# The separable convolution of eight images as 128-row products in column tiles

## The chip, the cores and the metric

One Trainium2 chip, eight cores, one image for each as its own; every core computes all eight images up to the last layer, since the quantisation takes its ranges over all of them. The time is that of the slowest core, in device microseconds (us). Before: 540.9 us, median of 3 runs (540.38 to 542.39).

## The reference

The part that the change touches is the key of the convolutional attention: nine taps along the 256 tokens of an image for each of 192 channels, then a product within each head of 16 channels, and a gate by the query.

```python
x = query.transpose(0, 2, 1)                       # query: the normalised tokens
dw = conv_general_dilated(x, dw_w, (1,), [(4, 4)], feature_group_count=d)      # 9 taps, channel by channel
dwg = dw.reshape(b, H, IPG, l)                     # H = 12 heads, IPG = 16
pw = einsum('bhil,hoi->bhol', dwg, pw_w).reshape(b, d, l) + pw_b[None, :, None]
ca = (pw.transpose(0, 2, 1) * query).reshape(b, l, H, IPG)
kern = einsum('blhi,hki->blhk', ca, ak_w) + ak_b   # then a softmax over the 9, as weights of a sliding window
```

## The kernel before

The channels lie in two chunks of 96 partitions, an image is 256 columns in a padded row of 264 (`qpad`). The eight images pass through an attention of 12 heads each, in one stream of 96 steps with 12 of lead and 15 of tail; the work of the next layer is hung on chosen steps (`hooks`), and what is left of it follows in a fixed order (`SLIDING`), each engine taking its own entries. For images 0 to 4 ScalarE multiplies six of the nine taps, GpSimd adds them up, and TensorE makes four products a chunk: three taps with merged weights, and the sum of the six. For images 5 to 7 TensorE makes nine products a chunk with merged weights, in three parts. The result in PSUM is gated by VectorE (`gate_query`), turned into kernel logits, a softmax, and weights of windows that are loaded from DRAM and summed on VectorE, GpSimd or TensorE.

Of the kernel before, what the change touches and what calls it, by code (L numbers as in the profile page):

```python
# [5 lines left out]
def conv_attn_hybrid_kernel(nc, A, out):  # L6
# [26 lines left out]
    SPREAD, SPREAD_BATCHES = 6, 5  # L33
# [20 lines left out]
    with ctx:  # L54
# [34 lines left out]
        pw_t = sb("pw_t", [CH, KC, CH])  # L89
        merged = sb("merged", [CH, KC, KW - SPREAD, CH])  # L90
        dw_sb = sb("dw_sb", [CH, KC, KW])
# [123 lines left out]
        taps = view(at, CH, [KC, SPREAD, S])  # L215
        qpad = view(at + KC * SPREAD * S, CH + 1, [KC, NB, SP_])
        catt = view(at + KC * SPREAD * S + SW, CH + 1, [KC, TOK])
# [7 lines left out]
        merged_all = view(q_at[0], CH, [KC, KW, CH])  # L225
# [60 lines left out]
        v_rows = dram("v_rows", (NB * SP_, C))  # L286

# [28 lines left out]
        sp_taps, sp_depth, sp_merged = sem("sp_taps"), sem("sp_depth"), sem("sp_merged")  # L316
# [34 lines left out]
        def after(eng, semaphore, count):  # L351

            if count > 0:
# [8 lines left out]
        TAPS_AT = 45  # L362
        NORM_AT, TURN_AT = (42, 54, 66, 78, 90, 98, 104), (43, 55, 67, 79, 91, 101)
        POINT_AT, GATE_AT = (64, 76, 88, 100, 109), (65, 77, 89, 101)
        PART_AT = (107,)
        TAP_ADDS = KC * SPREAD // 2 + 2 * KC
# [5 lines left out]
        MERGE_AT = (90,)  # L372
        CONV_PARTS = 3
        CONV_BANK, KERN_BANK, VALUES_BANK, FINAL_BANK = {4: 7, 5: 4, 6: 7, 7: 4}, 0, 1, 6

        SUMMED, SWAPPED = 3, range(4, 7)
        SLIDING = [("stats", 7), ("values", 4), ("part", (5, 1)), ("finish", 0), ("slide", 4), ("part", (5, 2)), ("gate", 4), ("turn", 6),
                   ("values", 5), ("slide", 5), ("part", (6, 0)), ("second", 2), ("norm", 7), ("gate", 5), ("turn", 7), ("finish", 1),
                   ("part", (6, 1)), ("slide", 6), ("kernels", 2), ("range", 2), ("part", (6, 2)), ("maxima", 2), ("round", 2), ("slide", 7),
                   ("exponents", 2), ("values", 6), ("weights", 2), ("second", 3), ("part", (7, 0)), ("range", 1), ("gate", 6), ("finish", 2),  # L380
                   ("part", (7, 1)), ("part", (7, 2)), ("slide", 9), ("slide", 8), ("second", 4), ("values", 7), ("sum", 6), ("gate", 7),
                   ("kernels", 3), ("final_norm", 0), ("final_norm", 1), ("finish", 3), ("maxima", 3), ("exponents", 3), ("sum", 8),
                   ("weights", 3), ("final", 0), ("slide", 11), ("final", 1), ("slide", 10), ("second", 5), ("final_norm", 2),
# [98 lines left out]
        loads.append((dw_sb[:, :, :], A["L2_attn_dw_w"].rearrange("(k p) a n -> p k (a n)", p=CH)))  # L482
# [54 lines left out]
        for kc in range(KC):  # L537
            prep.append((pw_blk[:, kc, :, :].rearrange("p n d -> p (n d)"), CH, CH, pw_t[:, kc, :]))
            prep.append((ak_blk[:, kc, :, :].rearrange("p n d -> p (n d)"), HC * KW, CH,
                         ak_bd[0:CH, kc, kc * HC * KW:(kc + 1) * HC * KW]))  # L540
            for oc in range(KC):
                prep.append((zc_raw[:, oc, kc * CH:(kc + 1) * CH], CH, CH, zc_t[:, kc, oc * CH:(oc + 1) * CH]))
                prep.append((pt_raw[:, oc, kc * CH:(kc + 1) * CH], CH, CH, pt_t[0:CH, kc, oc * CH:(oc + 1) * CH]))
        prep.append((rt_raw[:, 0:P], NE, P, rt_t[:, 0, :]))
        prep.append((rt_raw[:, P:C], NE, CR, rt_t[0:CR, 1, :]))
        N_PREP = len(prep)
# [218 lines left out]
        def _(pool):  # L765
# [97 lines left out]
            for kc in range(KC):  # L863
                for k in range(SPREAD, KW):
                    pool.tensor_scalar(merged[:, kc, k - SPREAD, :], pw_t[:, kc, :], dw_sb[:, kc, k:k + 1], None, ALU.mult)
# [16 lines left out]
            def add_taps(b):  # L882

                pool.wait_ge(sp_taps, b + 1)
                half, wide = SPREAD // 2, KC * SPREAD // 2
                for kc in range(KC):
                    for n in range(half):
                        pool.tensor_tensor(taps[:, kc, n, :], taps[:, kc, n, :], taps[:, kc, half + n, :], ALU.add).then_inc(sp_depth, 1)  # L888
                norm_power(b + 2)
                pool.wait_ge(sp_depth, TAP_ADDS * b + wide)  # L890
                for kc in range(KC):
                    pool.tensor_tensor(taps[:, kc, 0, :], taps[:, kc, 0, :], taps[:, kc, 1, :], ALU.add).then_inc(sp_depth, 1)
                pool.wait_ge(sp_depth, TAP_ADDS * b + wide + KC)
                for kc in range(KC):
                    pool.tensor_tensor(catt[0:CH, kc, b * S:(b + 1) * S], taps[:, kc, 0, :], taps[:, kc, 2, :], ALU.add).then_inc(sp_depth, 1)  # L895

            for b in range(SPREAD_BATCHES):
                add_taps(b)
# [75 lines left out]
        def _(pe):  # L974
# [151 lines left out]
            for n, (src, r, c, _) in enumerate(prep):  # L1126
                nc.tensor.transpose(ps[0:c, 2 + n // 4, n % 4 * P:n % 4 * P + r], src, ident[0:r, 0:r]).then_inc(front_tr, 1)

# [110 lines left out]
            def turn_norm(b):  # L1239
# [3 lines left out]
                after(pe, sp_ca, min(b - 1, 4))  # L1243
# [9 lines left out]
            def pointwise(b):  # L1253


                pe.wait_ge(sp_ones, 1)
                pe.wait_ge(sp_depth, TAP_ADDS * (b + 1))
                if b in CONV_BANK:
                    pe.wait_ge(att.mx_ready, NB * NH)
                else:  # L1260
                    pe.wait_ge(att.added, b + 4)
                    pe.wait_ge(ln2.ut_ready, ln2.first + b + 4)
                for kc in range(KC):
                    bank = ps[0:CH, CONV_BANK.get(b, 6), kc * S:(kc + 1) * S]
                    for k in range(SPREAD, KW):
                        nc.tensor.matmul(bank, merged[:, kc, k - SPREAD, :], qpad[0:CH, kc, b, k:k + S], start=k == SPREAD, stop=False)  # L1266
                    last = nc.tensor.matmul(bank, pw_t[:, kc, :], catt[0:CH, kc, b * S:(b + 1) * S], start=False, stop=True)
                last.then_inc(sp_conv, 1)

            def convolve(what):  # L1270

                b, part = what
                if part == 0:
                    pe.wait_ge(sp_merged, 1)
                    pe.wait_ge(ln2.ut_ready, ln2.first + b + 3)
                    if b == 5:
                        pe.wait_ge(att.o_copied, 3 * NB)
                    else:
                        pe.wait_ge(sp_ca, b - 1)
                steps = [(kc, k) for kc in range(KC) for k in range(KW)]  # L1280
                each = len(steps) // CONV_PARTS
                for kc, k in steps[part * each:(part + 1) * each]:
                    last = nc.tensor.matmul(ps[0:CH, CONV_BANK[b], kc * S:(kc + 1) * S], merged_all[:, kc, k, :],  # L1283
                                            qpad[0:CH, kc, b, k:k + S], start=k == 0, stop=k == KW - 1)
                if part == CONV_PARTS - 1:
                    last.then_inc(sp_conv, 1)
# [35 lines left out]
            def turn_weights(_):  # L1322
# [14 lines left out]
                for kc in range(KC):  # L1337
# [6 lines left out]
                      hooks((TURN_AT, turn_norm), (POINT_AT, pointwise), (KERN_AT, kernels), (VALUES_AT, conv_values),  # L1344
                            (PART_AT, lambda n: convolve((5, n)))))

# [12 lines left out]
            follow(turn=turn_norm, part=convolve, kernels=kernels, values=conv_values, sum=sum_window, final=final_turn,  # L1359
# [210 lines left out]
        def _(act):  # L1570
# [83 lines left out]
            for n, (_, r, c, dst) in enumerate(prep):  # L1654
                act.wait_ge(front_tr, 8 + min(n // 4 * 4 + 4, N_PREP))
                nc.scalar.activation(dst, ps[0:c, 2 + n // 4, n % 4 * P:n % 4 * P + r], ACT.Copy).then_inc(prep_ready, 1)
            group_apply(y_t, 1, range(HALF, NB))
# [93 lines left out]
            def multiply_taps(b, n):  # L1751

                if b >= SPREAD_BATCHES:
                    return
                if n == 0:
                    act.wait_ge(ln2.ut_ready, ln2.first + b + 3)
                    after(act, sp_depth, TAP_ADDS * b)
                for kc in range(KC):
                    last = nc.scalar.activation(taps[:, kc, n, :], qpad[0:CH, kc, b, n:n + S], ACT.Identity, scale=dw_sb[:, kc, n:n + 1])  # L1759
                if n == SPREAD - 1:  # L1760
                    last.then_inc(sp_taps, 1)
# [16 lines left out]
            def copy_sum(half):  # L1778

                b, tiles = half // 2, 1 + half % 2  # L1780
                if b == NB - 1 and tiles == 1:
# [8 lines left out]
                            *((TAPS_AT + n, lambda b, n=n: multiply_taps(b, n)) for n in range(SPREAD)),  # L1790
# [37 lines left out]
            follow(turn=copy_norm, exponents=kernel_exponents, values=copy_values, sum=copy_sum, round=round_w2, final_norm=final_norm,  # L1828
# [137 lines left out]
        def _(dve):  # L1966
# [352 lines left out]
            def merge_taps(_):  # L2319

                dve.wait_ge(att.st_ready, NH * 7)
                for kc in range(KC):
                    for k in range(KW):
# [414 lines left out]
```

## Time and profile before

| | before |
|---|---|
| time, median of 3 runs | 540.9 us |
| span of the profiled execution (core 5, the slowest) | 540.6 us |
| TensorE busy | 429.8 us, 80% |
| VectorE busy | 376.0 us, 70% |
| ScalarE busy | 239.7 us, 44% |
| GpSimd busy | 162.5 us, 30% |
| moved by DMA | 52.97 MB |

A record of TensorE is half of an fp32 product here: the 18 products of an image leave 36 records. The chain of waits is followed back from the last instruction; an engine's busy time counts for the end only where the chain goes through it. Between 300 and 317 us the last heads of the attention end, from 317 to about 392 us the sliding windows are worked off, and then the feed-forward layer starts.

### The profile page before, as it was taken

What the parts mean: (1) busy time and instruction counts of PE and PEld (TensorE: products, weight loads), DVE (VectorE), ACT (ScalarE), POOL (GpSimd) and SP (SyncE); (2) the same over time, 40 slices, a digit from 0 to 9 for tenths busy, and PEclk for the clock granted to TensorE, in tenths of its full rate; (3) what the DMA queues carried; (4) which work ended last, traced back from release to release, by engine and by line L of the source; (5) the groups of instructions that cost most, each with busy time, mean ns of one, the idle gap of its engine ahead of it and who ended that gap; (6) DMA issues with size and microseconds to landing.
All of it is one profiled execution on the core that took longest, in us unless ns stands there. A gap on an engine that the chain in (4) does not pass through costs nothing.

```text
span 540.6 us, 7538 instructions; the slowest of 8 cores (530.5 to 540.6 us)
## 1 busy us (share of the span) xinstructions
PE 429.8 (80%) x2545; PEld 312.8 (58%) x2545; DVE 376.0 (70%) x855; ACT 239.7 (44%) x494; POOL 162.5 (30%) x206
## 2 busy tenths in 40 slices
PE   3379899989898898899987879977528473885997
PEld 3243346459675666576775668877513162453896
DVE  4899735756486577867759888979377887873432
ACT  3445541143155356778666113142247690661331
POOL 5110111512024200532551975769411161000100
PEclk9656869788869699999997979999876867767799
DMA  5400004654856624550045358263005300600000
GB/s 131 104 5 1 0 0 129 209 171 144 270 172 207 180 68 129 148 149 3 2 127 148 123 159 285 82 212 133 0 1 160 74 0 5 173 0 2 0 2 16
DMA packets 36146, 52.97 MB, mean 98 GB/s; under 512 B 6374, under 2 KB 32060, under 8 KB 35084
## 3 DMA queue, kind: packets, MB, share of 16 engines
q1 hardware_dynamic: 34108, 48.95, 30.8%
q10 hardware_dynamic: 2000, 3.54, 2.1%
q8 instruction: 21, 0.34, 0.3%
q14 instruction: 17, 0.14, 0.1%
HBM read 37.42 MB, written 12.44 MB: 92 GB/s over the span
## 4 chain that ended last, share of the span: by engine, by line
PE 46%; DVE 23%; SPq 8%; POOL 7%; ACT 6%; issue 5%; DMA 4%; ACTq 0%; DVEq 0%; POOLq 0%
PE ps L1208 6%; PE ps L1283 4%; PE ps L1223 4%; PE ps L1554 3%; SPq L614 3%; PE ps L1544 3%; PE ps L1266 3%; PE ps L1049 2%; DVE arena L2510 2%; PE ps L1148 2%; PE ps L1306 2%; SPq L602 2%; SPq L626 2%; PE ps L1019 2%; PE ps L988 1%
## 5 line engine op out<-in xcount | busy, mean ns | idle before, releaser
L2007 DVE TENSOR_REDUCE nmx<-ps 128x2 f32<-128x512 f32 x96 | 63.3, 679 | 31.5 <-PE ps L988 31.1
L1578 ACT ACTIVATE arena<-ps 128x512 f32<-128x512 f32 x96 | 56.0, 588 | 51.4 <-PE ps L1006 50.8
L988 PE MATMUL ps<-k_slot,q_slot 112*128 112x256 f32 x192 | 46.8, 334 | 3.2 <-ACT arena L1714 1.9
L1006 PE MATMUL ps<-q_slot,k_slot 114*128 114x256 f32 x192 | 45.7, 324 | 3.8 <-DMA q_slot<-nmx_rows 2.9
L988 PEld LDWEIGHTS ps<-k_slot,q_slot 112*128 112x128 f32 x192 | 33.4, 213 | 12.2 <-issue 4.7
L888 POOL TENSOR_TENSOR arena<-arena 96x256 f32<-96x256 f32 x30 | 22.7, 790 | 54.1 <-ACT arena L1759 54.1
L1208 PE MATMUL ps<-arena,wqkv 96*96 96x512 f32 x64 | 37.1, 739 | 2.1 <-ACT arena L1649 2.1
L1006 PEld LDWEIGHTS ps<-q_slot,k_slot 114*128 114x128 f32 x192 | 32.4, 208 | 9.7 <-ACT arena L1578 4.8
L2371 DVE TENSOR_TENSOR arena<-arena 128x1728 f32<-128x1728 f32 x16 | 34.1, 2151 | 0.0
L1019 PE MATMUL ps<-arena 128*17 128x256 f32 x384 | 27.1, 402 | 0.0
L1759 ACT ACTIVATE arena<-arena,dw_sb 96x256 f32<-96x256 f32 x60 | 26.6, 498 | 0.3 <-POOL arena L895 0.3
L2703 DVE SCALAR_TENSOR_TENSOR res<-ps,arena,res 128x192 f32<-128x192 f32 x32 | 11.9, 413 | 20.3 <-PE ps L1554 20.3
L1319 PE MATMUL ps<-arena,ident 128*128 128x192 f32 x108 | 21.5, 361 | 5.3 <-DVE arena L2371 5.1
L1223 PE MATMUL ps<-arena,rel_bd 96*96 96x128 f32 x128 | 23.0, 352 | 2.5 <-DVE arena L2260 2.5
L813 POOL TENSOR_TENSOR gsm<-gsm,negh 96x8 f32<-96x8 f32 x4 | 7.0, 1742 | 58.4 <-DVE gsm L2116 58.4
L1208 PEld LDWEIGHTS ps<-arena,wqkv 96*96 96x96 f32 x64 | 12.2, 200 | 21.1 <-issue 20.5
L1283 PE MATMUL ps<-arena 96*96 96x256 f32 x108 | 24.3, 378 | 0.0
L1223 PEld LDWEIGHTS ps<-arena,rel_bd 96*96 96x96 f32 x128 | 20.0, 186 | 6.5 <-issue 4.2
L1319 PEld LDWEIGHTS ps<-arena,ident 128*128 128x128 f32 x108 | 20.2, 214 | 6.1 <-DVE arena L2371 6.0
L1049 PE MATMUL ps<-wproj,o_t_att 96*128 96x192 f32 (+1 forms) x64 | 15.0, 386 | 7.9 <-ACT o_t_att L1603 7.9
L1283 PEld LDWEIGHTS ps<-arena 96*96 96x96 f32 x108 | 17.4, 162 | 5.1
L909 POOL TENSOR_TENSOR arena<-arena 128x768 f32<-128x768 f32 x7 | 16.0, 2285 | 13.5 <-DVE arena L2371 13.3
(356 smaller groups left out, 1049.2 us busy)
## 6 DMA issues: line engine op xcount, KB each, us to landing
arena<-v_rows SPq DMA_DIRECT2D x16, 864.0 KB, 6.2
q_slot<-scr_q_top SPq DMA_DIRECT2D x12, 192.0 KB, 4.4
k_slot<-scr_k_top SPq DMA_DIRECT2D x12, 192.0 KB, 3.7
arena<-in_L_ffn_w_dram SPq DMA_DIRECT2D x1, 2304.0 KB, 13.1
q_slot<-arena SPq DMA_DIRECT2D x18, 96.0 KB, 2.7
res<-in_x_dram SPq DMA_DIRECT2D x4, 384.0 KB, 6.7
v_rows<-arena SPq DMA_DIRECT2D x8, 192.0 KB, 2.0
arena<-in_L_ffn_w_dram SPq DMA_DIRECT2D x1, 1536.0 KB, 8.2
```

Of the source, the lines that this page charges most:

```text
L988: last = nc.tensor.matmul(ps[:, SCORE_BANKS[j % 3], st * S:(st + 1) * S], q[0:-2, st * P:(st + 1) * P], k[0:-2, :], start=True, stop=True)
L1006: last = nc.tensor.matmul(ps[:, 2 + i % 2, tt * S:(tt + 1) * S], k[:, tt * P:(tt + 1) * P], q[:, :], start=True, stop=True)
L1019: last = nc.tensor.matmul(ps[32 * n:32 * n + V1_WIDE, 4, 0:S], values(i // NH, tt, i % NH), probs[:, i % 8, tt * S:(tt + 1) * S], start=tt ...
L1049: last = nc.tensor.matmul(ps[:, 6, st * C:(st + 1) * C], o_t_att[0:rows(kc), kc, st * P:(st + 1) * P], w_out[0:rows(kc), kc, :], start=kc ...
L1208: last = nc.tensor.matmul(ps[0:CH, bank, :], wqkv[0:CH, k, at:at + CH], xn[0:CH, k, n * BLK:(n + 1) * BLK], start=k == 0, stop=k == KC - 1)
L1223: last = nc.tensor.matmul(o, rel_bd[:, int(what == "rw"), i:i + IMG, :].rearrange("p k n -> p (k n)"), rhs, start=True, stop=True)
L1283: last = nc.tensor.matmul(ps[0:CH, CONV_BANK[b], kc * S:(kc + 1) * S], merged_all[:, kc, k, :], qpad[0:CH, kc, b, k:k + S], start=k == 0, ...
L1319: nc.tensor.matmul(bank, ident[:, :], windows[half % 4][:, k, :], start=k == 0, stop=False)
L1578: nc.scalar.activation(probs[:, i % 8, :], ps[:, 2 + i % 2, :], ACT.Exp).then_inc(a.p_ready, 1)
L1759: last = nc.scalar.activation(taps[:, kc, n, :], qpad[0:CH, kc, b, n:n + S], ACT.Identity, scale=dw_sb[:, kc, n:n + 1])
L2007: vec.tensor_reduce(mine, ps[:, SCORE_BANKS[j % 3], :].rearrange("p (t s) -> p t s", s=S), AX, ALU.max, negate=True).then_inc(a.mx_ready, 1)
L2371: vec.tensor_tensor(by_head, by_head, kern[:, half, :, :].rearrange("p h k -> p k h").unsqueeze(3).to_broadcast([P, KW, NH, D]), ALU.mult) ...
```

## The change

The nine taps are taken in three groups. 128 rows of a product are now 4 shifts x 32 channels: row group n holds the same 32 channels as the padded row moved by n columns. One product with its window at column 0 gives taps 0 to 3, one at column 4 gives taps 4 to 7, and one at column 5, with weights that are zero in all but the last row group, gives tap 8. A chunk of 96 channels is three such blocks of 32 outputs, which write three column tiles of the same bank. All eight images take this way: 3 groups x 6 blocks = 18 products of 128 x 32 with 256 columns. The shifted rows come by DMA: six stores of 32 x 264 to `x_cols` in DRAM, and one load of 128 partitions x 1,581 words, both issued by ScalarE. The multiplies of ScalarE, the sums of GpSimd, VectorE's merging of the weights and the parts (`PART_AT`) are gone. Two hooks move: the products of an image stand 12 steps earlier than before, and so does the gate.

```diff
-    SPREAD, SPREAD_BATCHES = 6, 5
+    SHIFTS, QUAD = 4, 32
+    TAP_AT = (0, 4, 5)
...
-        POINT_AT, GATE_AT = (64, 76, 88, 100, 109), (65, 77, 89, 101)
-        PART_AT = (107,)
+        STORE_COLS, LOAD_COLS = 1, 4
+        POINT_AT, GATE_AT = (52, 64, 76, 88, 100, 109), (53, 65, 77, 89, 101)
...
+            for u in range(C // QUAD):
+                kc, t = divmod(u, CH // QUAD)
+                mine = slice(t * QUAD, (t + 1) * QUAD)
+                for n in range(SHIFTS):
+                    last = nc.tensor.matmul(ps[n * QUAD:(n + 1) * QUAD, REP_BANK, u * QUAD:(u + 1) * QUAD],
+                                            pw_blk[:, kc, :, :].rearrange("p n d -> p (n d)")[:, mine], ident[0:CH, mine],
+                                            start=True, stop=True, tile_position=(0, n * QUAD))
...
-                for kc in range(KC):
-                    bank = ps[0:CH, CONV_BANK.get(b, 6), kc * S:(kc + 1) * S]
-                    for k in range(SPREAD, KW):
-                        nc.tensor.matmul(bank, merged[:, kc, k - SPREAD, :], qpad[0:CH, kc, b, k:k + S], start=k == SPREAD, stop=False)
-                    last = nc.tensor.matmul(bank, pw_t[:, kc, :], catt[0:CH, kc, b * S:(b + 1) * S], start=False, stop=True)
...
-                for kc, k in steps[part * each:(part + 1) * each]:
-                    last = nc.tensor.matmul(ps[0:CH, CONV_BANK[b], kc * S:(kc + 1) * S], merged_all[:, kc, k, :],
-                                            qpad[0:CH, kc, b, k:k + S], start=k == 0, stop=k == KW - 1)
...
+                pe.wait_ge(cols_loaded[b % 2], 16 * (b // 2 + 1))
...
+                for kc in range(KC):
+                    for g, at in enumerate(TAP_AT):
+                        for t in range(CH // QUAD):
+                            u = kc * CH // QUAD + t
+                            last = nc.tensor.matmul(ps[t * QUAD:(t + 1) * QUAD, CONV_BANK.get(b, 6), kc * S:(kc + 1) * S], conv_w[:, g, u, :],
+                                                    shifted[b % 2][:, u, at:at + S], start=g == 0, stop=g == len(TAP_AT) - 1,
+                                                    tile_position=(0, t * QUAD))
...
+            def store_columns(b):
+
+                act.wait_ge(ln2.ut_ready, ln2.first + b + 3)
                 for kc in range(KC):
-                    last = nc.scalar.activation(taps[:, kc, n, :], qpad[0:CH, kc, b, n:n + S], ACT.Identity, scale=dw_sb[:, kc, n:n + 1])
-                if n == SPREAD - 1:
-                    last.then_inc(sp_taps, 1)
+                    for t in range(CH // QUAD):
+                        act.dma_start(bass.AP(x_cols.tensor, b * C * SP_ + (kc * (CH // QUAD) + t) * SP_, [[C // QUAD * SP_, QUAD], [1, SP_]]),
+                                      qpad[t * QUAD:(t + 1) * QUAD, kc, b, :]).then_inc(cols_stored, 16)
+
+            def load_columns(b):
+
+                act.wait_ge(cols_stored, 16 * C // QUAD * (b + 1))
+                after(act, sp_conv, b - 1)
+                width = C // QUAD * SP_ - SHIFTS + 1
+                act.dma_start(shifted[b % 2][:, :, :].rearrange("p u s -> p (u s)")[:, 0:width],
+                              bass.AP(x_cols.tensor, b * C * SP_, [[1, SHIFTS], [C // QUAD * SP_, QUAD], [1, width]]))\
+                   .then_inc(cols_loaded[b % 2], 16)
...
-            def merge_taps(_):
-
-                dve.wait_ge(att.st_ready, NH * 7)
-                for kc in range(KC):
-                    for k in range(KW):
-                        last = vec.tensor_scalar(merged_all[:, kc, k, :], pw_t[:, kc, :], dw_sb[:, kc, k:k + 1], None, ALU.mult)
-                last.then_inc(sp_merged, 1)
```

The order behind the attention is written anew. Its beginning, before and after:

```diff
-        SLIDING = [("stats", 7), ("values", 4), ("part", (5, 1)), ("finish", 0), ("slide", 4), ("part", (5, 2)), ("gate", 4), ("turn", 6),
-                   ("values", 5), ("slide", 5), ("part", (6, 0)), ("second", 2), ("norm", 7), ("gate", 5), ("turn", 7), ("finish", 1),
-                   ("part", (6, 1)), ("slide", 6), ("kernels", 2), ("range", 2), ("part", (6, 2)), ("maxima", 2), ("round", 2), ("slide", 7),
...
+        SLIDING = [("stats", 7), ("values", 4), ("finish", 0), ("slide", 4), ("turn", 6), ("columns", 6), ("gate", 5), ("values", 5),
+                   ("spread", 6), ("slide", 5), ("second", 2), ("norm", 7), ("turn", 7), ("columns", 7), ("finish", 1), ("point", 6),
+                   ("spread", 7), ("slide", 6), ("kernels", 2), ("gate", 6), ("range", 2), ("maxima", 2), ("round", 2), ("slide", 7),
+                   ("point", 7), ("exponents", 2), ("values", 6), ("weights", 2), ("second", 3), ("gate", 7), ("range", 1), ("finish", 2),
+                   ("kernels", 3), ("slide", 9), ("maxima", 3), ("slide", 8), ("exponents", 3), ("second", 4), ("values", 7), ("sum", 6),
...
```

## Rows read from the trace of the kernel before

**Rows 1.** Chain of waits behind the attention: start us, us, engine, tile, line, records.

```profile
322.69 5.18 PE ps L1283 x24
...
340.91 7.78 PE ps L1283 x36
```

**Rows 2.** The page: three of the costliest groups, and the window loads.

```profile
L1019 PE MATMUL ps<-arena 128*17 128x256 f32 x384 | 27.1, 402 | 0.0
L1759 ACT ACTIVATE arena<-arena,dw_sb 96x256 f32<-96x256 f32 x60 | 26.6, 498 | 0.3 <-POOL arena L895 0.3
...
L1283 PE MATMUL ps<-arena 96*96 96x256 f32 x108 | 24.3, 378 | 0.0
...
arena<-v_rows SPq DMA_DIRECT2D x16, 864.0 KB, 6.2
```

**Rows 3.** Busy time by engine in two stretches behind the attention.

```profile
core 5: us, PE busy (x) PEld busy (x) DVE busy (x) ACT busy (x) POOL busy (x), PEclk, DMA share, GB/s
...
317.00:337.00 20.00, 20.00 (x105) 16.14 (x104) 17.41 (x33) 4.32 (x8) 12.40 (x15) 0.95 0.62 202
337.00:355.00 18.00, 18.00 (x102) 15.48 (x101) 14.81 (x23) 3.59 (x10) 12.82 (x13) 1.00 0.22 75
```

More of the change, by code:

```diff
@@ L88, in conv_attn_hybrid_kernel @@
         rel_bd = sb("rel_bd", [CH, 2, REL, HC])
-        pw_t = sb("pw_t", [CH, KC, CH])
-        merged = sb("merged", [CH, KC, KW - SPREAD, CH])
-        dw_sb = sb("dw_sb", [CH, KC, KW])
+        pw_rep = sb("pw_rep", [P, C // QUAD, QUAD])
+        conv_w = sb("conv_w", [P, len(TAP_AT), C // QUAD, QUAD])
+        dw_rep = sb("dw_rep", [P, C // QUAD, KW])
         pw_b = sb("pw_b", [CH, KC])
@@ L214, in conv_attn_hybrid_kernel @@
         at = q_at[2] + SW + NT * NH * (KW + 2)
-        taps = view(at, CH, [KC, SPREAD, S])
-        qpad = view(at + KC * SPREAD * S, CH + 1, [KC, NB, SP_])
-        catt = view(at + KC * SPREAD * S + SW, CH + 1, [KC, TOK])
+        SHIFTED = SP_ - SHIFTS + 1
+        XS = C // QUAD * SP_
+        shifted = [view(at + i * XS, P, [C // QUAD, SP_]) for i in range(2)]
+        qpad = view(at + 2 * XS, CH + 1, [KC, NB, SP_])
+        catt = view(at + 2 * XS + SW, CH + 1, [KC, TOK])
         WIN = KW * C
@@ L224, in conv_attn_hybrid_kernel @@
         at = q_at[2] + SW
-        merged_all = view(q_at[0], CH, [KC, KW, CH])
         kern = view(at, P, [NT, NH, KW])
@@ L286, in conv_attn_hybrid_kernel @@
         v_rows = dram("v_rows", (NB * SP_, C))
+        x_cols = dram("x_cols", (NB, C * SP_))
         x_loaded = [sem(f"x_loaded{half}") for half in range(2)]
@@ L315, in conv_attn_hybrid_kernel @@
         v_loaded = [sem(f"v_loaded{i}") for i in range(4)]
-        sp_taps, sp_depth, sp_merged = sem("sp_taps"), sem("sp_depth"), sem("sp_merged")
+        cols_stored = sem("cols_stored")
+        cols_loaded = [sem(f"cols_loaded{i}") for i in range(2)]
         W1_BANKS = (1, 7, 6)
@@ L360, in conv_attn_hybrid_kernel @@
         TAIL = 15
-        TAPS_AT = 45
+        STORE_COLS, LOAD_COLS = 1, 4
         NORM_AT, TURN_AT = (42, 54, 66, 78, 90, 98, 104), (43, 55, 67, 79, 91, 101)
-        POINT_AT, GATE_AT = (64, 76, 88, 100, 109), (65, 77, 89, 101)
-        PART_AT = (107,)
-        TAP_ADDS = KC * SPREAD // 2 + 2 * KC
+        POINT_AT, GATE_AT = (52, 64, 76, 88, 100, 109), (53, 65, 77, 89, 101)
         LAST_STEP = NB * NH + TAIL
@@ L371, in conv_attn_hybrid_kernel @@
         HALVES_AT = (92, 95, 101, 104)
-        MERGE_AT = (90,)
-        CONV_PARTS = 3
-        CONV_BANK, KERN_BANK, VALUES_BANK, FINAL_BANK = {4: 7, 5: 4, 6: 7, 7: 4}, 0, 1, 6
+        CONV_BANK, KERN_BANK, VALUES_BANK, FINAL_BANK = {5: 7, 6: 4, 7: 7}, 0, 1, 6
         SUMMED, SWAPPED = 3, range(4, 7)
-        SLIDING = [("stats", 7), ("values", 4), ("part", (5, 1)), ("finish", 0), ("slide", 4), ("part", (5, 2)), ("gate", 4), ("turn", 6),
-                   ("values", 5), ("slide", 5), ("part", (6, 0)), ("second", 2), ("norm", 7), ("gate", 5), ("turn", 7), ("finish", 1),
-                   ("part", (6, 1)), ("slide", 6), ("kernels", 2), ("range", 2), ("part", (6, 2)), ("maxima", 2), ("round", 2), ("slide", 7),
[L380 to L383, printed above, removed]
+        SLIDING = [("stats", 7), ("values", 4), ("finish", 0), ("slide", 4), ("turn", 6), ("columns", 6), ("gate", 5), ("values", 5),
[3 more added lines that the diff above has]
+                   ("kernels", 3), ("slide", 9), ("maxima", 3), ("slide", 8), ("exponents", 3), ("second", 4), ("values", 7), ("sum", 6),
+                   ("weights", 3), ("final_norm", 0), ("final_norm", 1), ("finish", 3), ("sum", 8),
+                   ("final", 0), ("slide", 11), ("final", 1), ("slide", 10), ("second", 5), ("final_norm", 2),
                    ("final_norm", 3), ("finish", 4), ("sum", 10), ("extremes", 0), ("extremes", 1), ("slide", 13), ("final", 2), ("final", 3),
@@ L481, in conv_attn_hybrid_kernel @@
         loads.append((rt_raw[:, :], A["L3_ffn_router_w"]))
-        loads.append((dw_sb[:, :, :], A["L2_attn_dw_w"].rearrange("(k p) a n -> p k (a n)", p=CH)))
+        for n in range(SHIFTS):
+            loads.append((dw_rep[n * QUAD:(n + 1) * QUAD, :, 0:KW - n],
+                          dap("L2_attn_dw_w", n, [[KW, QUAD], [QUAD * KW, C // QUAD], [1, KW - n]])))
         loads.append((pw_b[:, :], vec_chunks("L2_attn_pw_b", 0, KC)))
@@ L537, in conv_attn_hybrid_kernel @@
         for kc in range(KC):
-            prep.append((pw_blk[:, kc, :, :].rearrange("p n d -> p (n d)"), CH, CH, pw_t[:, kc, :]))
             prep.append((ak_blk[:, kc, :, :].rearrange("p n d -> p (n d)"), HC * KW, CH,
@@ L545, in conv_attn_hybrid_kernel @@
         prep.append((rt_raw[:, P:C], NE, CR, rt_t[0:CR, 1, :]))
-        N_PREP = len(prep)
+        N_PREP = len(prep) + 1
+        REP_BANK = 7
         V_UNITS = NT // 2
@@ L860, in norm_powers @@
                     pool.tensor_tensor(rstd[:, tiles], veps[:, tiles], negh[:, 0:2], ALU.pow).then_inc(ln.rstd_ready, 1)
-            for kc in range(KC):
-                for k in range(SPREAD, KW):
-                    pool.tensor_scalar(merged[:, kc, k - SPREAD, :], pw_t[:, kc, :], dw_sb[:, kc, k:k + 1], None, ALU.mult)
+            pool.wait_ge(prep_ready, N_PREP)
+            for g, k in enumerate(TAP_AT[:2]):
+                step(pool.tensor_tensor(conv_w[:, g, :, :], pw_rep[:, :, :], dw_rep[:, :, k:k + 1].to_broadcast([P, C // QUAD, QUAD]), ALU.mult))
+            step(pool.memset(conv_w[:, 2, :, :], 0.0))
+            last_quad = slice(P - QUAD, P)
+            step(pool.tensor_tensor(conv_w[last_quad, 2, :, :], pw_rep[last_quad, :, :],
+                                    dw_rep[last_quad, :, TAP_AT[2]:TAP_AT[2] + 1].to_broadcast([QUAD, C // QUAD, QUAD]), ALU.mult))
             pool.wait_ge(v_padded, 16 * 2)
@@ L881, in _ @@
             norm_power(1)
-            def add_taps(b):
-                pool.wait_ge(sp_taps, b + 1)
-                half, wide = SPREAD // 2, KC * SPREAD // 2
-                for kc in range(KC):
[L887 to L898, printed above, removed]
+            for b in range(2, NB - 1):
+                norm_power(b)
             def sum_values(half):
@@ L1127, in _ @@
                 nc.tensor.transpose(ps[0:c, 2 + n // 4, n % 4 * P:n % 4 * P + r], src, ident[0:r, 0:r]).then_inc(front_tr, 1)
+            for u in range(C // QUAD):
+                kc, t = divmod(u, CH // QUAD)
+                mine = slice(t * QUAD, (t + 1) * QUAD)
+                for n in range(SHIFTS):
+                    last = nc.tensor.matmul(ps[n * QUAD:(n + 1) * QUAD, REP_BANK, u * QUAD:(u + 1) * QUAD],
+                                            pw_blk[:, kc, :, :].rearrange("p n d -> p (n d)")[:, mine], ident[0:CH, mine],
+                                            start=True, stop=True, tile_position=(0, n * QUAD))
+            last.then_inc(front_tr, 1)
             group_means(1)
@@ L1242, in turn_norm @@
                 pe.wait_ge(ln2.u_ready, b + 1)
-                after(pe, sp_ca, min(b - 1, 4))
+                after(pe, sp_ca, min(b, 5))
                 pe.wait_ge(ln2.ut_ready, ln2.first + b + 2)
@@ L1251, in turn_norm, with convolve @@
                 last.then_inc(ln2.tr_ready, 1)
-            def pointwise(b):
+            def convolve(b):
                 pe.wait_ge(sp_ones, 1)
-                pe.wait_ge(sp_depth, TAP_ADDS * (b + 1))
-                if b in CONV_BANK:
+                pe.wait_ge(cols_loaded[b % 2], 16 * (b // 2 + 1))
+                if b not in CONV_BANK:
+                    pe.wait_ge(att.added, b + 3)
+                    pe.wait_ge(ln2.ut_ready, ln2.first + b + 3)
+                elif CONV_BANK[b] == 4:
+                    pe.wait_ge(att.o_copied, 3 * NB)
+                else:
@@ L1259, in pointwise @@
                     pe.wait_ge(att.mx_ready, NB * NH)
-                else:
-                    pe.wait_ge(att.added, b + 4)
-                    pe.wait_ge(ln2.ut_ready, ln2.first + b + 4)
+                    pe.wait_ge(sp_ca, b - 1)
                 for kc in range(KC):
-                    bank = ps[0:CH, CONV_BANK.get(b, 6), kc * S:(kc + 1) * S]
-                    for k in range(SPREAD, KW):
-                        nc.tensor.matmul(bank, merged[:, kc, k - SPREAD, :], qpad[0:CH, kc, b, k:k + S], start=k == SPREAD, stop=False)
-                    last = nc.tensor.matmul(bank, pw_t[:, kc, :], catt[0:CH, kc, b * S:(b + 1) * S], start=False, stop=True)
@@ L1268, in pointwise @@
-                last.then_inc(sp_conv, 1)
[L1270 to L1281, printed above, removed]
-                for kc, k in steps[part * each:(part + 1) * each]:
-                    last = nc.tensor.matmul(ps[0:CH, CONV_BANK[b], kc * S:(kc + 1) * S], merged_all[:, kc, k, :],
-                                            qpad[0:CH, kc, b, k:k + S], start=k == 0, stop=k == KW - 1)
-                if part == CONV_PARTS - 1:
-                    last.then_inc(sp_conv, 1)
+                    for g, at in enumerate(TAP_AT):
[4 more added lines that the diff above has]
+                                                    tile_position=(0, t * QUAD))
@@ L1343, in _ @@
                       lambda b, tt, h: v1[:, 2 * b + tt, h, :], prob_t, wproj, slot_loaded,
-                      hooks((TURN_AT, turn_norm), (POINT_AT, pointwise), (KERN_AT, kernels), (VALUES_AT, conv_values),
-                            (PART_AT, lambda n: convolve((5, n)))))
+                      hooks((TURN_AT, turn_norm), (POINT_AT, convolve), (KERN_AT, kernels), (VALUES_AT, conv_values)))
             def final_turn(b):
@@ L1357, in final_turn @@
                 last.then_inc(ln2f.tr_ready, 1)
-            follow(turn=turn_norm, part=convolve, kernels=kernels, values=conv_values, sum=sum_window, final=final_turn,
+            follow(turn=turn_norm, point=convolve, kernels=kernels, values=conv_values, sum=sum_window, final=final_turn,
                    quantise=turn_weights)
@@ L1654, in _ @@
             for n, (_, r, c, dst) in enumerate(prep):
-                act.wait_ge(front_tr, 8 + min(n // 4 * 4 + 4, N_PREP))
+                act.wait_ge(front_tr, 8 + min(n // 4 * 4 + 4, len(prep)))
                 nc.scalar.activation(dst, ps[0:c, 2 + n // 4, n % 4 * P:n % 4 * P + r], ACT.Copy).then_inc(prep_ready, 1)
+            act.wait_ge(front_tr, 8 + N_PREP)
+            nc.scalar.activation(pw_rep[:, :, :].rearrange("p u o -> p (u o)"), ps[:, REP_BANK, 0:C], ACT.Copy).then_inc(prep_ready, 1)
             group_apply(y_t, 1, range(HALF, NB))
@@ L1749, in copy_norm @@
                                      ACT.Copy).then_inc(ln2.ut_ready, 1)
[L1751 to L1757, printed above, removed]
-                for kc in range(KC):
-                    last = nc.scalar.activation(taps[:, kc, n, :], qpad[0:CH, kc, b, n:n + S], ACT.Identity, scale=dw_sb[:, kc, n:n + 1])
-                if n == SPREAD - 1:
-                    last.then_inc(sp_taps, 1)
+            def store_columns(b):
+                act.wait_ge(ln2.ut_ready, ln2.first + b + 3)
+                for kc in range(KC):
+                    for t in range(CH // QUAD):
[8 more added lines that the diff above has]
+                   .then_inc(cols_loaded[b % 2], 16)
             def kernel_exponents(nb):
@@ L1789, in _ @@
                       hooks((tuple(i + 1 for i in TURN_AT), copy_norm),
-                            *((TAPS_AT + n, lambda b, n=n: multiply_taps(b, n)) for n in range(SPREAD)),
+                            (tuple(i + 1 + STORE_COLS for i in TURN_AT), store_columns),
+                            (tuple(i + 1 + LOAD_COLS for i in TURN_AT), load_columns),
                             (EXPONENTS_AT, kernel_exponents), (tuple(i + 1 for i in VALUES_AT), copy_values)))
@@ L1826, in copy_weights @@
                 nc.scalar.activation(f_s2row.rearrange("p (k c) -> p k c", k=KC), ps[:, 2:4, 2 * C:2 * C + CH], ACT.Copy).then_inc(f_w2t_ready, 1)
-            follow(turn=copy_norm, exponents=kernel_exponents, values=copy_values, sum=copy_sum, round=round_w2, final_norm=final_norm,
+            follow(turn=copy_norm, columns=store_columns, spread=load_columns, exponents=kernel_exponents, values=copy_values, sum=copy_sum, round=round_w2, final_norm=final_norm,
                    final=final_copy, copy=copy_weights)
@@ L2317, in gate_query @@
                 last.then_inc(sp_ca, 1)
-            def merge_taps(_):
-                dve.wait_ge(att.st_ready, NH * 7)
-                for kc in range(KC):
-                    for k in range(KW):
-                        last = vec.tensor_scalar(merged_all[:, kc, k, :], pw_t[:, kc, :], dw_sb[:, kc, k:k + 1], None, ALU.mult)
-                last.then_inc(sp_merged, 1)
             def kernel_maxima(nb):
@@ L2415, in _ @@
             attention(att, 0, NB, hooks((29, norm_variances), (HALVES_AT, weigh_values), (NORM_AT, norm_batch), (GATE_AT, gate_query),
-                                        (MAXIMA_AT, kernel_maxima), (WEIGHTS_AT, kernel_softmax), (MERGE_AT, merge_taps)))
+                                        (MAXIMA_AT, kernel_maxima), (WEIGHTS_AT, kernel_softmax)))
             follow(slide=weigh_values, stats=last_statistics, norm=norm_batch, gate=gate_query, maxima=kernel_maxima,
```

## The prediction

> The change acts in two places. While the attention runs, TensorE is the engine that is nearly full, and the convolution of images 0 to 4 is a hook between its heads. Behind it, from 317 to 355 us, TensorE has no gap at all, and the chain runs through its whole-tap products: 5.18 us for 24 records, later 7.78 us for 36 [rows 1]. So there the 54 products of images 5 to 7 are paid in full: 108 records, 24.3 us [rows 2].
>
> New price: 18 products an image, three side by side in column tiles. The kernel has such products already, four side by side: 384 records, 48 groups of four, 27.1 us, so 0.565 us a group [rows 2]. Six groups an image make 3.4 us, 10.2 us for three images, against 24.3: TensorE is freed of 14.1 us. For images 0 to 4 it is even: eight products at 0.43 us are 3.5 us, the new ones 3.4.
>
> Not all of that reaches the end. In the same stretch VectorE is busy 17.41 of 20 and 14.81 of 18 us [rows 3]; its idle time, 2.6 + 3.2 = 5.8 us, is about what a faster TensorE can take out before VectorE, with its sliding windows, bounds the stage. I add 3 us, an estimate, for the 18 VectorE products of weights that go and for the work taken off ScalarE (26.6 us, 60 records [rows 2]) and GpSimd, which let the last heads finish earlier. I take off 2 us for the new waits: every image's columns go to DRAM and come back as some 810 KB, and a window load of 864 KB takes 6.2 us to land [rows 2], while only four heads lie between the load and the products. For images 0 and 1 that load meets those of later queries and keys. Sum: 5.8 + 3 - 2 = about 7 us off 540.9, 534 us.
>
> The strongest way to the other side: the column loads land late for most images, TensorE and the load of the row maxima behind them in ScalarE's queue wait 2 to 3 us for each of eight, and the end comes out at 548 us.
>
> I expect 534 us, with a range of 525 to 542; chances 0.76 faster, 0.12 within 0.5%, 0.12 slower.

## The result and the profile after

| | before | after |
|---|---|---|
| time, median of 4 runs | 540.64 us | 643.96 us |
| ratio to before | | 1.1909 (1.1842 to 1.1976) |
| span of the profiled execution | 540.6 us | 642.8 us (core 3) |
| TensorE busy | 429.8 us, 80% | 423.9 us, 66% |
| VectorE busy | 376.0 us, 70% | 362.8 us, 56% |
| ScalarE busy | 239.7 us, 44% | 216.9 us, 34% |
| GpSimd busy | 162.5 us, 30% | 125.5 us, 20% |
| moved by DMA | 52.97 MB | 61.11 MB |

The kernel became 103 us slower, and no engine has more to do: all four are busy for less time than before. So the loss is waiting. From the first projection of the attention to the last it took 129.5 us before and 202.4 us now, and from there to the first product of the feed-forward layer 93.7 us before and 126.5 us now: some 73 us were lost in the attention and 33 us behind it.

First the page of the kernel after: the groups that answer to [rows 2], with the DMA issues. Behind the bar stand the busy time, the mean of one record, the idle time of the engine ahead of the group, and what ended most of it.

```profile
L1269 PE MATMUL ps<-arena,conv_w 128*32 128x256 f32 x288 | 38.8, 586 | 99.5 <-issue 99.5
...
L1010 PE MATMUL ps<-arena 128*17 128x256 f32 x384 | 27.7, 410 | 0.0
...
arena<-v_rows SPq DMA_DIRECT2D x16, 864.0 KB, 6.1
arena<-x_cols ACTq DMA_DIRECT2D x8, 790.5 KB
...
x_cols<-arena ACTq DMA_DIRECT2D x48, 33.0 KB, 1.6
```

One line holds nearly the whole loss: TensorE stood idle 99.5 us just before the new products. "Issue" is no cause but the lack of one: no instruction of another engine ended that wait. The only wait at that place which is not for an engine is the one for the column load, whose landing time the page does not give.

The list of waits for TensorE gives the number of times (us in all, times, longest):

```profile
PE ps L1269 <- issue: 99.5, 8, 19.6
PE ps L1040 <- ACT o_t_att L1588: 10.5, 6, 5.2
```

Eight times, once for each image, 12.4 us on average. The chain of waits of after, which answers to [rows 1], shows the first of these waits (image 0) and the longest (image 6): start, us, what.

```profile
219.38 15.78 issue
235.16 5.34 PE ps L1269 x36
...
408.77 19.60 issue
428.37 4.32 PE ps L1269 x36
```

The timeline of image 1 in the kernel after shows what happens between:

```profile
246.57 3.52 ACTq L1743 DMA_DIRECT2D x_cols<-arena  x6
...
250.19 1.08 ACT L1563 ACTIVATE arena<-ps 128x512 f32<-128x512 f32 x2 [3.17 <-issue]
250.94 0.77 PE L997 MATMUL ps<-q_slot,k_slot 114*128 114x256 f32 x2 [2.09 <-ACT arena L1563]
...
253.21 0.59 ACTq L1751 DMA_DIRECT2D arena<-x_cols  x1
253.91 0.60 ACT L1563 ACTIVATE arena<-ps 128x512 f32<-128x512 f32 x1 [1.27 <-DMA x_cols<-arena]
...
271.06 2.36 PE L1269 MATMUL ps<-arena,conv_w 128*32 128x256 f32 x15 [11.88 <-issue]
```

Two things are to be seen. ScalarE issues the six stores for 3.52 us, and its next exponentials come after 3.17 us of idle time, so TensorE waits 2.09 us for them. Then the load is issued at 253.21, and the products start at 271.06: 17.9 us for 790 KB, where a window load of 864 KB takes 6.1 us to land.

Why so long is told by the windows, busy time by engine with the granted clock, the DMA share and GB/s. These stretches of the kernel after lie inside the loads of images 1, 2 and 7, with hardly another transfer in flight:

```profile
259.00:271.00 12.00, 0.18 (x2) 0.00 (x0) 1.95 (x8) 1.22 (x4) 0.00 (x0) 0.58 0.25 69
290.00:300.00 10.00, 0.86 (x8) 0.66 (x6) 2.46 (x8) 1.49 (x4) 0.00 (x0) 0.75 0.22 64
432.00:444.00 12.00, 2.65 (x28) 1.99 (x19) 8.31 (x14) 2.93 (x5) 4.68 (x5) 0.76 0.22 61
```

A DMA share of 0.25 is what four of 16 engines at full work would give. The transfer is alone, and yet it runs at 61 to 69 GB/s.

The stage behind the attention, which answers to [rows 3], now lies at 391 to 449 us and is full of holes:

```profile
391.00:411.00 20.00, 8.70 (x60) 5.68 (x60) 11.62 (x17) 1.58 (x3) 8.68 (x11) 0.67 0.35 107
411.00:429.00 18.00, 0.63 (x6) 0.45 (x9) 1.17 (x1) 0.59 (x1) 2.24 (x3) 0.50 0.50 188
429.00:449.00 20.00, 10.09 (x87) 5.88 (x79) 8.31 (x14) 2.93 (x5) 4.81 (x5) 0.68 0.16 41
```

### The profile page after: what moved, and what is told of

Same layout as the page of the kernel before. It is cut to its first block, busy times and chain, and to the rows that moved or that the text cites. A ratio compares the mean times of both kernels' runs of the same rounds, so it can differ in the third digit from the quotient of the medians.

```text
span 642.8 us, 7764 instructions; the slowest of 8 cores (627.4 to 642.8 us)
## 1 busy us (share of the span) xinstructions
PE 423.9 (66%) x2691; PEld 299.1 (47%) x2691; DVE 362.8 (56%) x837; ACT 216.9 (34%) x433; POOL 125.5 (20%) x154
## 2 busy tenths in 40 slices
DMA packets 40131, 61.11 MB, mean 95 GB/s; under 512 B 7798, under 2 KB 35020, under 8 KB 39068
## 4 chain that ended last, share of the span: by engine, by line
PE 40%; issue 19%; DVE 19%; POOL 6%; SPq 5%; ACT 4%; DMA 4%; ACTq 2%; DVEq 0%; POOLq 0%
PE ps L1269 6%; PE ps L1207 5%; PE ps L1222 3%; PE ps L1539 3%; SPq L616 3%; PE ps L1529 2%; PE ps L1040 2%; DMA q_slot<-nmx_rows 2%; PE ps L997 2%; ACTq L1743 2%; PE ps L1010 2%; DVE arena L2495 2%; PE ps L979 2%; PE ps L1147 2%; SPq L628 1%
## 5 line engine op out<-in xcount | busy, mean ns | idle before, releaser
L1269 PE MATMUL ps<-arena,conv_w 128*32 128x256 f32 x288 | 38.8, 586 | 99.5 <-issue 99.5
L1269 PEld LDWEIGHTS ps<-arena,conv_w 128*32 128x32 f32 x288 | 18.4, 163 | 116.9 <-issue 116.0
L2307 DVE SCALAR_TENSOR_TENSOR arena<-ps,pw_b,arena 96x256 f32<-96x256 f32 x16 | 7.0, 474 | 68.6 <-PE ps L1269 68.6
L883 POOL TENSOR_TENSOR rstd<-veps,negh 128x2 f32<-128x2 f32 x8 | 7.4, 919 | 175.2 <-DVE veps L2292 175.2
L2356 DVE TENSOR_TENSOR arena<-arena 128x1728 f32<-128x1728 f32 x16 | 31.6, 1989 | 0.9 <-DMA arena<-v_rows 0.9
L1040 PE MATMUL ps<-wproj,o_t_att 96*128 96x192 f32 (+1 forms) x64 | 16.4, 413 | 10.5 <-ACT o_t_att L1588 10.5
L1539 PE MATMUL ps<-arena 128*128 128x192 f32 x96 | 19.6, 341 | 0.7 <-DVE res L2688 0.6
```

The lines of the kernel that those rows point to most:

```text
L1040: last = nc.tensor.matmul(ps[:, 6, st * C:(st + 1) * C], o_t_att[0:rows(kc), kc, st * P:(st + 1) * P], w_out[0:rows(kc), kc, :], start=kc ...
L1269: last = nc.tensor.matmul(ps[t * QUAD:(t + 1) * QUAD, CONV_BANK.get(b, 6), kc * S:(kc + 1) * S], conv_w[:, g, u, :], shifted[b % 2][:, u, ...
L1539: last = nc.tensor.matmul(ps[:, 4 + e % 2, t * C:(t + 1) * C], m_hb[:, m % 4, t * P:(t + 1) * P], m_w2[:, m, :], start=m == ch[0], stop=m ...
L2356: vec.tensor_tensor(by_head, by_head, kern[:, half, :, :].rearrange("p h k -> p k h").unsqueeze(3).to_broadcast([P, KW, NH, D]), ALU.mult) ...
```

## The experiments

The theory from the two traces: the load's access is 4 shifts x 32 channels x 1,581 words, its first dimension is 4 long, and so only four DMA engines carry it. Rivals: source rows that start one to three words off are slow; the mere volume; the size of a single DMA; ScalarE's queue; or the products and the new order themselves.

### Four loads, one for each shift

```diff
-                act.dma_start(shifted[b % 2][:, :, :]...[:, 0:width],
-                              bass.AP(x_cols.tensor, b * C * SP_, [[1, SHIFTS], [C // QUAD * SP_, QUAD], [1, width]]))
+                for n in range(SHIFTS):
+                    act.dma_start(shifted[b % 2][n * QUAD:(n + 1) * QUAD, :, :]...[:, 0:width],
+                                  bass.AP(x_cols.tensor, b * C * SP_ + n, [[C // QUAD * SP_, QUAD], [1, width]]))
...
```

> Edit: the one load of an image's shifted columns (source order 4 shifts, 32 channels, 1,581 words) becomes four loads, one for each shift, of 32 partitions each; the bytes, the rows, the shifts and the place in the program stay. Theory (few DMA engines): in the changed kernel the 128 packets of one load are in flight 3.5 at a time on average and take 11 to 18 us, where the 128 packets of a window load run 13 at a time and take 3 us, because the first dimension of the access is 4 long; with 32 rows in that place the packets spread, the burst falls to 3 to 5 us, TensorE's 99.5 us of waiting ahead of the products nearly vanish, and the kernel takes 535 to 555 us. Rival 1 (rows that start a word off, or the sheer volume of 6.5 MB more): shifts and bytes are the same, so the kernel stays at 630 to 645 us. Rival 2 (ScalarE's queue is the cost): three more issues of 0.6 us an image, so the kernel gets slower, 650 us or more.

Measured: 582.28 us, 1.077 of before (1.0682 to 1.0858). 62 us of the 103 are back, far below what both rivals allow; but the kernel is 27 us above the upper end of what the theory expected. TensorE's wait ahead of the products fell from 99.5 to 33.5 us. The rest has several sources, and the chain of waits of this run shows one that the edit itself brought in, for image 0 (start, us, what):

```profile
213.98 3.98 ACTq L1752
217.99 2.01 ACTq L1752
...
222.41 6.64 issue
229.05 5.14 PE ps L1269 x36
```

The third of the four issues held ScalarE for 3.98 us and the fourth for 2.01 us, while the loads of the next queries and keys, issued by SyncE, were under way. So this edit spreads the load and burdens ScalarE at the same time, and it is no clean test of the first dimension.

### One load, all rows unshifted

```diff
-                              bass.AP(x_cols.tensor, b * C * SP_, [[1, SHIFTS], [C // QUAD * SP_, QUAD], [1, width]]))
+                              bass.AP(x_cols.tensor, b * C * SP_, [[0, SHIFTS], [C // QUAD * SP_, QUAD], [1, width]]))
```

> Edit: the one load of the changed kernel keeps its form of 4 x 32 rows, but the shift is 0 for all four, so that all the rows start where the store put them; the convolution is not computed rightly. Theory (few DMA engines, by the first dimension of 4): nothing changes, 635 to 650 us, the packets again 3 to 4 at a time. Rival (source rows off by 1 to 3 words are slow to read): the load gets as fast as a window load, 3 to 5 us, and the kernel takes 535 to 580 us.

Measured: 648.31 us in one run, 0.7% above the changed kernel and nowhere near the 535 to 580 us of the rival. The load of image 2, alone in flight, in the windows of this run:

```profile
291.00:300.00 9.00, 0.00 (x0) 0.00 (x0) 1.77 (x7) 1.00 (x4) 0.00 (x0) 0.76 0.23 68
```

Again 0.23 of the DMA engines and 68 GB/s. Rows that start off by a word or three cost nothing that shows here.

### Channels first, shifts within

```diff
-                              bass.AP(x_cols.tensor, b * C * SP_, [[1, SHIFTS], [C // QUAD * SP_, QUAD], [1, width]]))
+                              bass.AP(x_cols.tensor, b * C * SP_, [[C // QUAD * SP_, QUAD], [1, SHIFTS], [1, width]]))
```

> Edit: still one load an image, with the same 128 rows of 1,581 words from the same places, the same shifts and the same landing area; only the order of the first two dimensions of the source is changed, 32 channels first and the 4 shifts within. Row 4q + n instead of row 32n + q then takes channel q moved by n, so the products work on rows in another order and the keys are not the reference's. Theory (the length of the first dimension sets how many DMA engines take part): the packets run 12 to 14 at a time, a burst takes 3 to 6 us where the table is free, and the kernel takes 565 to 585 us, at or a little under the 582 us with four loads, since ScalarE issues one load and not four. Rival (it was the size of one single DMA, 790 KB behind one instruction, that four loads broke up): 630 to 650 us, packets 3 to 4 at a time.

Measured: 572.64 us, 1.0595 of before (1.0493 to 1.0696). Two words changed places, the same bytes come from the same places in one DMA, and 71 us are gone: that is the clean test. (The rows meet the weights of other channels, so this kernel only prices the load; its keys are others.) From the packet records, the time from an image's first to last packet (128 packets of 6,324 bytes) and how many were in flight on average, that is the sum of the packets' times over that time:

```
image                           0     1     2     3     4     5     6     7
changed kernel, us           14.4  13.9  12.0  12.3  18.4  13.5  11.2  13.4
               in flight      3.5   3.5   3.8   3.7   2.9   3.7   3.6   3.7
unshifted rows, us           14.7  13.0  12.4  12.8  19.6  12.3  10.4  11.6
               in flight      3.1   3.7   3.8   3.5   2.8   3.6   3.8   3.9
channels first, us            8.2   3.6   2.5   3.4   4.6   2.6   3.6   3.4
               in flight      5.1  10.9  13.3  12.3   7.0  13.9   8.7  12.0
```

The windows say the same of image 1, and the page of this run now has a landing time too, 6.5 us:

```profile
249.00:253.00 4.00, 0.38 (x6) 0.33 (x9) 1.59 (x6) 0.78 (x3) 0.00 (x0) 1.00 0.69 217
...
arena<-x_cols ACTq DMA_DIRECT2D x8, 790.5 KB, 6.5
```

(The second line is the page's, section on DMA issues.) 217 GB/s in place of 69.

TensorE's wait ahead of the products fell from 99.5 to 29.0 us, by 70.5 us, nearly the whole difference between the two kernels. What is left of it falls on four images, and the longest wait is that of image 6, behind the attention. The list of waits, and image 6 in the timeline:

```profile
PE ps L1269 <- issue: 29.0, 4, 13.7
...
342.48 4.08 ACTq L1743 DMA_DIRECT2D x_cols<-arena  x6
...
352.90 0.52 ACTq L1751 DMA_DIRECT2D arena<-x_cols  x1
...
361.84 4.91 PE L1269 MATMUL ps<-arena,conv_w 128*32 128x256 f32 x36 [13.67 <-issue]
```

From the first store to the products 19.4 us pass, of which the load's packets take 3.6 us.

### No way over DRAM at all

Both the six stores and the load of each image are out, with ScalarE's wait between them. The two buffers are filled once from the input:

```diff
+            sp.wait_ge(att.loaded[2], 16 * FIRST_LOADS[2])
+            for i in range(2):
+                width = C // QUAD * SP_
+                sp.dma_start(shifted[i].rearrange("p u s -> p (u s)"), dap("x", i * 512, [[width, P], [1, width]])).then_inc(cols_loaded[i], 16)
...
-                pe.wait_ge(cols_loaded[b % 2], 16 * (b // 2 + 1))
+                pe.wait_ge(cols_loaded[b % 2], 16)
...
```

> Edit: the changed kernel without the way over DRAM, neither the six stores nor the load of any image, nor ScalarE's wait for the stores; the two buffers of shifted columns are filled once from the input x by the load queue, well ahead of image 0, so the products stand where they stood but work on other data than the queries, and the keys are not the reference's. It prices all the rest of the change. Theory (the whole loss hangs on the way over DRAM, and the forecast of TensorE's saving was sound): 528 to 539 us, 1.008 or less of the kernel before turned to 0.975 to 0.997 of it, and 18 products of an image take 2.7 to 3.0 us at the full clock. Rival (the products in column tiles, or the new order of the work behind the attention, are themselves slower, since the changed kernel shows 5.3 us for an image): 545 to 560 us.

Measured: 537.53 us, 0.9927 of before (0.9886 to 0.9969). The products are no cause of the loss. Their group on the page, and two images in the chain of waits:

```profile
L1273 PE MATMUL ps<-arena,conv_w 128*32 128x256 f32 x288 | 25.7, 423 | 0.0
```

```profile
223.55 2.72 PE ps L1273 x36
...
326.97 4.44 PE ps L1273 x36
```

All eight images took 25.7 us, where the same group cost 38.8 us in the changed kernel. The first of the two rows is image 0, while the attention keeps TensorE going, the second is image 6, behind the attention. The windows of this run show the granted clock of the first, then the stage that answers to [rows 3], which holds the second; the last line is the changed kernel's, for its 5.34 us of image 0:

```profile
223.50:226.20 2.70, 2.70 (x37) 1.36 (x36) 1.82 (x8) 1.09 (x4) 0.00 (x0) 1.00 0.90 207
...
314.00:334.00 20.00, 15.75 (x125) 9.60 (x127) 17.53 (x31) 2.17 (x4) 11.38 (x13) 0.76 0.59 188
334.00:352.00 18.00, 14.63 (x81) 13.28 (x76) 16.51 (x24) 4.31 (x8) 12.54 (x11) 0.72 0.22 78
...
235.16:240.50 5.34, 5.33 (x37) 2.47 (x37) 0.00 (x0) 0.00 (x0) 0.00 (x0) 0.51 0.00 0
```

TensorE is no longer full there (15.75 of 20 and 14.63 of 18 us), its granted clock is 0.76 and 0.72 where it was 0.95 and 1.00, and VectorE is still idle for 2.5 + 1.5 us. Just behind these 38 us VectorE stands 4.53 us for one of its window loads; in the kernel before, the same group (line 2371 there) shows no idle time:

```profile
360.32 1.96 DVE L2352 TENSOR_TENSOR arena<-arena 128x1728 f32<-128x1728 f32 x1 [4.53 <-DMA arena<-v_rows]
```

Two marks tell how the stage behind the attention fared: the last projection of the attention, and the first product of the feed-forward layer (the first of the two times at the end of its line). The kernel before, then this run:

```profile
313.95 2.92 PE L1049 MATMUL ps<-wproj,o_t_att 96*128 96x192 f32 x8 [4.33 <-ACT o_t_att L1603]
...
L1390 PE MATMUL ps<-arena x48: 376/379/634, 407.6 to 423.2; 96*128 96x512 bf16 x48
...
311.24 2.93 PE L1044 MATMUL ps<-wproj,o_t_att 96*128 96x192 f32 x8 [5.27 <-ACT o_t_att L1592]
...
L1379 PE MATMUL ps<-arena x48: 377/379/634, 402.3 to 417.8; 96*128 96x512 bf16 x48
```

The attention ends 2.7 us earlier, and the stage between the marks takes 91.1 us in place of 93.7.

### The stores alone

As the last, but with the six stores and ScalarE's wait for them back in their places.

> Edit: as the one without the way over DRAM, but with the six stores of every image and with ScalarE's wait for their landing back in their places; only the loads per image are gone, so again the keys are not the reference's. It splits what is left in the kernel with four loads (582 us) between ScalarE held up by stores and TensorE waiting for loads. Theory A (ScalarE held up: 3.5 us of issues an image, then up to 4 us until the stores have landed, while exponentials stand behind them in its order): 15 to 35 us above the one without the trip. Theory B (only the loads count): within 5 us of it.

Measured: 555.11 us, 1.0284 of before (1.0239 to 1.033), 17.6 us above the kernel without the trip, inside the range of theory A, ScalarE held up. Its chain of waits agrees: 4% of the 553.7 us run through the issues of the stores and 3% through their landing. Its timeline in this run, first for image 1, then for image 5 at the end of the attention:

```profile
234.45 2.67 ACTq L1747 DMA_DIRECT2D x_cols<-arena  x6
...
237.96 0.47 PE L1001 MATMUL ps<-q_slot,k_slot 114*128 114x256 f32 x2 [1.23 <-ACT arena L1567]
...
322.12 0.56 ACT L1760 ACTIVATE arena<-arena 128x432 f32<-128x432 f32 x1 [10.79 <-DMA x_cols<-arena]
322.59 0.58 ACT L1592 ACTIVATE o_t_att<-ps 96x512 f32<-96x512 f32 x1
...
323.22 2.93 PE L1044 MATMUL ps<-wproj,o_t_att 96*128 96x192 f32 x8 [10.15 <-ACT o_t_att L1592]
```

For image 1 the issues take 2.67 us and cost TensorE 1.23 us. For image 5 ScalarE executed nothing for 10.79 us: its six issues, begun at 311.36, took 3.90 us of them, and the rest was the wait for their landing. The copy of the attention's output stood behind that wait, and TensorE waited 10.15 us for the copy. But in the run without the trip TensorE already waited 5.27 us at this place, and the twelve heads before it took 24.0 us here and 21.7 us there. So this place is 2.4 us of the loss. The rest is spread: the last five of the eight images took 1.1 to 2.8 us longer each, the attention from its first projection to its last 134.2 us in place of 124.2.

Put in a row, by the ratios, each step times 540.6 us:

| kernel | ratio to before | step |
|---|---|---|
| no way over DRAM | 0.9927 | -3.9 us |
| + six stores an image, with ScalarE's wait | 1.0284 | +19 us (17.6 by the medians) |
| + one load an image, channels first | 1.0595 | +17 us |
| the same load, its 4 shifts first: the change | 1.1909 | +71 us |

## Why the prediction was wrong

The forecast was 534 us with a range of 525 to 542; the kernel took 643.96 us against 540.64.

**The main cause.** Each image's shifted columns come back from DRAM in one DMA whose source is written as 4 shifts, then 32 channels, then 1,581 words. With 4 as the first dimension only about four of the 16 DMA engines' worth of work is in flight: the packets run 3 to 4 at a time and take 11 to 18 us, at 61 to 69 GB/s where the load is alone. In the attention four heads lie between its issue and the products that need it. That is about 6 us, an estimate from the kernel without the trips, where twelve heads take about 17 us. So TensorE stood idle 99.5 us in eight waits. With nothing but the two first dimensions exchanged, same bytes, same places, one DMA, the kernel took 572.64 us, 71 us less, and the eight waits shrank to four of 29.0 us together. With the rows unshifted but 4 still first it stayed at 648.31 us, so it is not the odd start of the rows.

The Trainium skill has a rule for this, in "DMA: Bandwidth & Descriptors", section "Why a DMA increments its semaphore by 16 and not by 1": a DMA runs on the largest number of engines, up to 16, that divides the slowest dimension of both access patterns. By that rule the load has 4 engines and with channels first 16; the traces agree, with 2.9 to 3.8 packets in flight against 11 to 14 in five of the eight images (5 to 9 in the other three).

**The step that failed: the price of the new waits.** The forecast took off 2 us for them, because a window load of 864 KB lands in 6.2 us and the column load has about as many bytes. The bytes were right, the shape was not looked at. The window load is read with 128 as its first dimension, the column load with 4. Measured, the waits ahead of the products alone were 99.5 us. The forecast's worst case had the right symptom, late column loads, but at 2 to 3 us for each image; it was 12.4 us, and the reason, the shape of the load, stands nowhere in the forecast.

**A second term put at nothing: what the stores cost ScalarE.** The forecast had no price for six stores an image that ScalarE issues itself, nor for its wait until they land, nor for the exponentials that stand behind both in its order; its worst case names only the load of the row maxima that is queued behind. With stores and that wait but no loads the kernel took 555.11 us, against 537.53 us with neither: 17.6 us. The cost is spread: ScalarE spent 2.7 to 4.0 us an image on the issues, and the last five images each took 1.1 to 2.8 us longer. The longest stop of ScalarE at the stores was 10.79 us, 3.90 of them issuing and the rest waiting for the landing. How the 17.6 us divide between issuing and waiting was not tested. Even with the quick load, channels first, the change loses: 1.0595 of before.

**The price of the products was sound.** Forecast 3.4 us an image, from a group of four column tiles; measured without the trips 25.7 us for eight images, 3.2 us each, and 2.72 us for an image at a granted clock of 1.00. The 5.34 us that the changed kernel shows are no price of the products: TensorE had stood idle for 15.78 us before them, and the granted clock of the products' stretch, 235.16 to 240.50 us, was 0.51, the level of 1.2 GHz instead of 2.4.

**The gain was half the size.** Apart from the waits the forecast had 8.8 us (5.8 of VectorE's idle time behind the attention and 3 for the work taken off). Without any trip over DRAM the kernel gained 3.9 us (0.9927). The saving of about 14 us of TensorE was real (busy 429.8 us before, 415.8 without the trips), and the attention ended 2.7 us earlier, near the 3 us forecast. The term of 5.8 us fell short: the stage from there to the feed-forward layer became only 2.6 us shorter, 91.1 us in place of 93.7. (These are one trace each, on different cores, whose attentions begin 2.6 us apart, so the 2.7 us are rough.) VectorE stayed idle for 4.0 of 38 us where it had been idle for 5.8. Just behind them it stood 4.5 us for one of its own window loads (they landed in 8.0 us in the median, 6.2 before), where the group showed no idle time before; and TensorE, no longer full, got a granted clock of 0.76 and 0.72 in place of 0.95 and 1.00, and took 4.44 us for the products of image 6 there, at 0.62. How the shortfall divides between these two was not tested.

What remains open: the 17 us of the load with channels first are measured as one term. TensorE still waited ahead of the products of four images, 29.0 us in all: 8.1, 3.9 and 3.4 us in the attention, 13.7 us for image 6 behind it. The longest burst is that of image 0, 8.2 us with 5.1 packets in flight, while the loads of later queries and keys run. For image 6 the burst took only 3.6 us, but the load was issued 10.4 us after the first store. How much of the term is the collision, how much the stores that come late before the load, and how much the short lead was not tried.

## What to carry to other kernels

Price a DMA by its shape and not by its bytes: look at the first dimension of both sides, and compare with a transfer of a similar one (with 32 first the column load landed in 6.5 us, the window load with 128 in 6.1). When a transfer is slow, read the DMA share of a stretch in which it is alone; 0.25 at 69 GB/s, where the same bytes can run at 217, points to 4 of 16 engines at work, and the packets in flight, 3 to 4, say the same. And a DMA issue is work of the engine that issues it, and a wait for its landing holds all that stands behind it, so neither belongs on an engine with urgent work behind.

## What the runs showed of the hardware

- By the order of two dimensions in one access pattern, the same 790 KB moved in 2.5 to 8.2 us (32 first) or in 11.2 to 18.4 us (4 first).
- Source rows that start 4, 8 or 12 bytes off the others cost nothing that the runs can show (643.96 us with, 648.31 us without).
- The issue of a 33 KB store on ScalarE's queue took 0.44 us in the median, and that of a 198 KB load up to 3.98 us while other loads were under way; during that stop no other instruction of ScalarE began.
- After 15.78 us of idle time TensorE took 5.34 us for 18 products that cost 2.72 us in a busy stretch, so waiting was paid a second time in the work behind it.
